# A gated recurrence over 512 steps: the memory scan's row in SBUF instead of PSUM

**Trace summary.** How to read it: one execution, slowest core, us unless ns; L and a number is a source line. 1 busy time by engine, 2 the same in 40 slices (tenths; PEclk the granted TensorE clock), 3 DMA queues, 4 the chain that set the end, 5 groups by cost and what they waited for, 6 DMA issues and landing times.

```text
span 921.4 us, 51961 instructions
## 1 busy us (share of the span) xinstructions
PE 797.6 (87%) x20806; PEld 716.7 (78%) x20806; DVE 526.2 (57%) x2720; ACT 407.6 (44%) x2185; POOL 232.4 (25%) x1046
## 2 busy tenths in 40 slices
PE   3888888888888888888888888888888888888887
PEld 2778777777777777787777777777877777777776
DVE  5555555555555555555555555555555555555555
ACT  3444444444444444444444444444444444444443
POOL 3222222222222222222222222222222222222222
PEclk9555555555555555555555555555555555555555
DMA  2000000000000000000000000000000000000000
GB/s 89 3 11 11 11 11 0 11 11 11 11 11 0 11 11 11 11 3 9 11 11 11 11 0 11 11 11 11 6 6 11 11 11 11 0 11 11 11 6 6
DMA packets 10231, 10.26 MB, mean 11 GB/s; under 512 B 1264, under 2 KB 9712, under 8 KB 10224
## 3 DMA queue, kind: packets, MB, share of 16 engines
q1 hardware_dynamic: 9936, 10.10, 3.4%
q10 hardware_dynamic: 288, 0.07, 0.0%
HBM read 5.97 MB, written 4.19 MB: 11 GB/s over the span
## 4 chain that ended last, share of the span: by engine, by line
PE 60%; DVE 16%; ACT 15%; issue 8%; DMA 1%; SPq 0%; POOL 0%; ACTq 0%; POOLq 0%; DVEq 0%
PE bank_r L484 28%; PE bank_z L484 17%; DVE highs L386 15%; PE bank_c L496 14%; ACT bank_mix L299 10%; ACT bank_mix L292 6%; DMA wi<-w_input 1%; DVE wi L371 0%; DVE tops L327 0%; PE bank_c L443 0%; PE bank_r L443 0%; PE bank_z L443 0%; SPq L186 0%; ACT wi L271 0%; SPq L177 0%
## 5 line engine op out<-in xcount | busy, mean ns | idle before, releaser
L484 PEld LDWEIGHTS bank_r<-highs,ws 128*128 128x128 f16 x4096 | 149.7, 106 | 186.2 <-DVE highs L386 186.2
L484 PE MATMUL bank_r<-highs,ws 128*128 128x8 f16 x4096 | 193.2, 171 | 105.8 <-DVE highs L386 98.9
L243 POOL TENSOR_TENSOR unscaled<-carry,shrink 128x16 f32<-128x16 f32 x512 | 112.7, 220 | 579.4 <-DVE carry L388 579.4
L381 DVE TENSOR_TENSOR_SCAN bank_memory<-reset_row,bank_c 128x48 f32<-128x48 f32 x512 | 133.8, 261 | 216.5 <-ACT reset_row L288 216.5
L303 ACT ACTIVATE carry<-carry 128x16 f32<-128x16 f32 x512 | 115.9, 226 | 240.8 <-DVE carry L388 240.8
L386 DVE TENSOR_TENSOR_SCAN highs<-bank_mix,carry 128x48 f16<-128x48 f32 x512 | 131.5, 257 | 151.6 <-ACT bank_mix L299 151.6
L484 PE MATMUL bank_z<-highs,ws 128*128 128x8 f16 x4096 | 181.7, 168 | 0.0
L288 ACT ACTIVATE reset_row<-bank_r 128x16 f32<-128x16 f32 x512 | 97.8, 191 | 131.6 <-PE bank_r L484 121.7
L484 PEld LDWEIGHTS bank_z<-highs,ws 128*128 128x128 f16 x4096 | 148.9, 104 | 0.0
L496 PE MATMUL bank_c<-pairs,ws 128*128 128x16 f16 x2048 | 143.5, 191 | 0.0
L292 ACT ACTIVATE bank_mix<-bank_z 128x16 f32<-128x16 f32 x512 | 86.0, 168 | 127.0 <-PE bank_z L484 127.0
(11 more groups left out here) (72 smaller groups left out, 815.1 us busy)
## 6 DMA issues: line engine op xcount, KB each, us to landing
X<-x SPq DMA_DIRECT2D x33, 128.0 KB, 2.1
y<-X SPq DMA_DIRECT2D x32, 128.0 KB, 1.7
ws<-w_state SPq DMA_DIRECT2D x2, 384.0 KB, 3.7
wi<-w_input SPq DMA_DIRECT2D x2, 384.0 KB, 5.7
bias<-bias ACTq DMA_DIRECT2D x1, 64.0 KB, 4.3
h_sb<-h ACTq DMA_DIRECT2D x1, 8.0 KB, 3.6
```

The source lines that it names most:

```text
L243: nc.gpsimd.tensor_tensor(unscaled[:, new, :], state(new), state_shrink.broadcast_to([P, G]), ALU.mult).then_inc(unscaled_ready, 1)
L381: nc.vector.tensor_tensor_scan(memory, reset_row[:, :], memory_sums(par, sg), 0.0, ALU.mult, ALU.add).then_inc(memory_ready, 1)
L484: last = nc.tensor.matmul(step_sums(gate, par, sg, o), weights(ws, part, kc, gate, o), half_columns(half, q, kc), start=False, stop=True, ...
```

**Timings so far.**

- time, median of 3: 926.51 us (926.02 to 926.73)
- the profiled execution's own time: 923.56 us
- its span: 921.4 us
- TensorE granted clock, mean: 0.513
- busy: PE: 797.6 us (87%)
- busy: PEld (weight loads): 716.7 us (78%)
- busy: DVE: 526.2 us (57%)
- busy: ACT: 407.6 us (44%)
- busy: POOL: 232.4 us (25%)
- chain that ended last: PE 60%; DVE 16%; ACT 15%; issue 8%

**Reference program.**

```python
def step(h, x_t):
    fused = sigmoid(concatenate([x_t, h]) @ w_W + w_b)
    hidden_state, output_state = split(fused, 2)
    memory_state = x_t @ wx_W + wx_b + hidden_state * (h @ wh_W + wh_b)
    h_new = output_state * h + (1.0 - output_state) * tanh(memory_state)
    return (h_new, h_new)
...
return x + swapaxes(hs, 0, 1)
```

**Patch.** The memory scan writes its row of 128 x 48 fp32 values to a new tile in SBUF, `memory_row`, and the tanh reads every third value there. The PSUM bank keeps its two uses at the start, finding the scales of the weights and the state, and is renamed `bank_scales`. The order of instructions and the waits stay as they were.

```diff
+        memory_row = sb("memory_row", [P, MEMORY * G], fp32)
...
-        bank_memory = pb("bank_memory")
-        memory = bank_memory[:, 0:MEMORY * G]
+        bank_scales = pb("bank_scales")
...
                     act.wait_ge(memory_ready, n * BLOCK + (s + 1))
-                    nc.scalar.activation(mix_row[:, 1::MIX], memory[:, 2::MEMORY], ACT.Tanh, scale=to_one
+                    nc.scalar.activation(mix_row[:, 1::MIX], memory_row[:, 2::MEMORY], ACT.Tanh, scale=to_one
                                          ).then_inc(candidate_ready, 1)
...
                     dve.wait_ge(memory_operands, two_a_step)
-                    nc.vector.tensor_tensor_scan(memory, reset_row[:, :], memory_sums(par, sg), 0.0,
+                    nc.vector.tensor_tensor_scan(memory_row[:, :], reset_row[:, :], memory_sums(par, sg), 0.0,
                                                  ALU.mult, ALU.add).then_inc(memory_ready, 1)
```

More of the change, by code:

```diff
@@ L338, in _ @@
             dve.wait_ge(peaks_turned, 1)
-            nc.vector.tensor_reduce(top_peak[:, :], bank_memory[0:2, 0:P], AX.X, ALU.max).then_inc(peak_steps, 1)
+            nc.vector.tensor_reduce(top_peak[:, :], bank_scales[0:2, 0:P], AX.X, ALU.max).then_inc(peak_steps, 1)
             dve.wait_ge(consts_ready, 2)
@@ L344, in _ @@
             dve.wait_ge(peaks_spread, 1)
-            nc.vector.tensor_scalar(shrink[:, :], bank_memory[:, P:P + 2], 1.0 / LARGEST, None, ALU.mult
+            nc.vector.tensor_scalar(shrink[:, :], bank_scales[:, P:P + 2], 1.0 / LARGEST, None, ALU.mult
                                     ).then_inc(unit_steps, 1)
@@ L452, in _ @@
             pe.wait_ge(peak_steps, TOPS + 4)
-            nc.tensor.matmul(bank_memory[0:2, 0:P], peak_powers[:, :].bitcast(bf16)[:, 1::2], identity[:, :],
+            nc.tensor.matmul(bank_scales[0:2, 0:P], peak_powers[:, :].bitcast(bf16)[:, 1::2], identity[:, :],
                              start=True, stop=True).then_inc(peaks_turned, 1)
             pe.wait_ge(peak_steps, TOPS + 6)
-            nc.tensor.matmul(bank_memory[:, P:P + 2], ones[:, :], apart[:, :], start=True, stop=True
+            nc.tensor.matmul(bank_scales[:, P:P + 2], ones[:, :], apart[:, :], start=True, stop=True
                              ).then_inc(peaks_spread, 1)
```

**Predicted.** The kernel was taken as one chain of 512 dependent steps: +33 ns for the tanh and -10 ns for the scan make +23 ns a step, about +12 us in all, to 938 us, range 925 to 944 us.

**Outcome.** The edit cost 1.0% of the run time.

| | before | after |
|---|---|---|
| time, median | 926.62 us | 936.10 us (935.11 to 936.75) |
| ratio | 1 | 1.0103, 95% interval 1.0085 to 1.0120 |
| span of the traced execution | 921.4 us | 932.9 us |

The median before takes in a fourth execution here. The kernel is 9.5 us slower, 18.5 ns in each of the 512 steps. On the chip of four of the experiments that kernel took 924.31 us, on that of the fifth 926.44 us, so each experiment is given by its ratio to the kernel before on its own chip. The ratios are those on record; they differ from the quotients of the medians by 0.0002 at most.

What follows compares the result with a forecast made beforehand.

Steps and rivals of the forecast that it cites:

- What bounds the kernel: Whole kernel: one chain of 512 dependent steps, about 1.76 us each; memory scan and tanh are links that nothing covers.
- Which input releases the tanh: Tanh on ScalarE: the memory scan sets its start, so a shorter scan is gained in full, a longer tanh lost in full.
- The scan's term: Memory scan on VectorE, now writing SBUF: 4 ns saved by one row, 30 by another, weighted to -10 ns a step.
- The tanh's term: Tanh on ScalarE, now reading SBUF: 35 ns for the source from two rows, entered as about +33 ns a step.
- The way to end faster: Scan saves its full 30 ns, tanh costs 15 ns at most: -15 ns a step, 919 us; chance of faster 0.09.

Runs made afterwards that it cites:

- the fifth: The changed kernel with the two waits ahead of the tanh in the other order, first memory scan, then y: 904.46 us against 926.44 us, ratio 0.9763.

**Why the prediction was right in direction and near in size, and which terms were off.**

**The main cause.** The loss is the tanh's read from SBUF instead of PSUM, on the chain of every one of 512 steps. The tanh went from 168 to 194 ns. With this part of the change alone, the tanh reading a row of zeros in SBUF and the scan still writing PSUM, the kernel took 1.0150 times the time of before (1.0134 to 1.0166). The scan's write to SBUF is a small gain: alone it gave 0.9956 (0.9942 to 0.9969). The product, 1.0105, agrees with the 1.0103 (1.0085 to 1.0120) of the whole change.

**What bounds the kernel: held.** It was read as one chain of steps, in which the memory scan and the tanh are links that nothing covers. Per usual step the tanh's read added 27.0 ns from its start to the start of the next scan, and the scan's write took 7.6 ns from its start to that of the tanh. The sum of 19.4 ns, times 512, is 9.9 us; 9.5 us were measured.

**Which input releases the tanh: held in 15 of 16 steps.** The prediction said that the memory scan does, so that a shorter scan would be gained in full. It took from the first step of a block, where the tanh starts only 0.08 us behind the sigmoid of z, that ScalarE isn't what it waits for in the usual step, at 0.14 us. A usual step is one of the 15 of 16 in which the tanh also waits for GpSimd's addition to the output, y. With the changed kernel's memory scan cut to half its columns (254 to 203 ns) the tanh came 50.5 ns sooner after the scan's start, and the time fell to 0.9853 of that before. In the first step of a block it is the other way: the tanh stands 81.0 ns behind the sigmoid of z before and after the change, so there ScalarE sets the start, and the scan's saving came to only 1.8 ns from scan to tanh. "Gained in full" was one sixteenth too much.

**The scan's term: 10 ns forecast, 7 measured.** Two rows gave 4 and 30 ns, and their weighting gave 10. The scan into `highs`, 257 ns and also begun after idle time, was the better likeness for 254 ns. The scan into `carry`, 231 ns, starts while the one ahead of it is still running, and the changed scan, which also writes fp32 from SBUF and PSUM to SBUF, didn't come near it.

**The tanh's term: 33 ns forecast, 26 measured.** This is the term that was most off. It came from two different instructions, a negating copy from SBUF (226 ns) and the reset sigmoid from PSUM (191 ns), whose difference of 35 ns was put down to the source. The tanh reading neighbouring values of SBUF took 187 ns, 19 more than from PSUM; in steps of 12 bytes 195 ns, 7 to 8 more. So the 27 ns are about 19 for the memory and 7 for the step; what the other 8 of the 35 are was not measured. The two terms were both too large and of opposite sign, so the sum of 23 ns came close to 19, and 938 us to 936.1 us: that the total was off by less than the tanh's term is luck.

**The way to end faster: neither half of it came in its size.** It wanted 30 ns less of scan and at most 15 ns more of tanh; 7 and 26 were measured. The suspicion behind it, that the 35 ns belong in part to the copy, was right for about 8 of them.

The Trainium skill, page "Advanced Engine Details and Errata", section "The Read-Write Bubble", says that on this chip the memories' latency is exposed between ScalarE's and VectorE's instructions, and that "ScalarE is closer to PSUM, VectorE is closer to SBUF". The traces agree on both engines: 19 ns more for ScalarE's read from SBUF, 7 ns less for VectorE's write to it. The balance in this kernel: with the tile in SBUF its ScalarE end costs about three and a half times what its VectorE end gains, 27.0 against 7.6 ns a step, and still two and a half times, 19 ns, without the 12-byte steps.

The same page of the Trainium skill, section "SBUF Cachelines", says that SBUF is read in lines of 16 bytes, and that a read needs at least two hits in a line to hide the access. The 12-byte steps put one or two of the values in a line. The runs agree in direction: 187 ns for neighbouring values, 195 ns in steps of 12 bytes, over 16 values. They don't show how the 7 to 8 ns split among the values.

**What the prediction had in its rows and left lying.** It noted that the tanh starts 0.36 us after the scan's start in the usual step, but 0.30 us where there is no wait for y, and used this only to tell what releases the tanh. So the scan's end alone did not set the tanh's start. These 60 ns are over twice the change's cost in a step. In the usual steps the wait for the scan, written last, is a separate instruction of ScalarE's queue; its record starts 32 ns after the scan's end, and the tanh starts 67 ns later still. With the two waits swapped, so that the one for y is the separate one, the changed kernel took 904.46 us, 0.9763 (0.9734 to 0.9791) of the kernel before. The Trainium skill, page "Perfetto Trace Analysis", section "Identifying Dependency Chains", says that an instruction which waits on several engines may have EventSemaphore instructions ahead of it for the further conditions. The traces agree: 480 such instructions, in just the steps with two waits.

**What to carry to other kernels.**

In this chain of small dependent steps, a tile that ScalarE reads was worth more in PSUM than in SBUF (at 16 values in each of 128 partitions), even though VectorE wrote it a little faster to SBUF. Price each end by an instruction of the same engine that starts the same way (after idle time or behind another), and change one thing at a time between the rows that are subtracted. Ask of each link which of its inputs comes last, by a step in which one of them is missing. Where an instruction waits for two things, look which of the two waits stands as an instruction of its own, and let it be the one that is fulfilled early: that moved 63 ns in each usual step here, about three times the change itself (18.5 ns).

**What was not expected of the hardware.**

- A separate wait in ScalarE's queue costs when it is the one that comes last: 354 ns from the scan's start to the tanh's start, against 295 to 298 ns with that wait on the tanh itself. The same 17 ns instruction with a wait long fulfilled left the tanh as soon as in the steps without it, 81 ns behind the sigmoid of z.
- The tanh's recorded length depends on which of its inputs comes last. Reading the row that the scan has written, it took 189 ns where it starts 81 ns behind the sigmoid of z and the scan has been over for 41 ns or more: in 31 of the 32 first steps of the changed kernel, and in all 480 usual steps with the waits swapped. It took 194 to 197 ns where the scan's end came last. That doesn't hang on the separate wait: in one first step of each of these two kernels the tanh, with the scan's wait on itself, starts only 34 ns after the scan's end, and it took 194 and 197 ns. Why it is so is not shown.
- ScalarE's two sigmoids have the same function and shape, read PSUM and start after idle time, and differ in where they write: 191 ns for the one into `reset_row` in SBUF, 168 ns for the one into `mix_row` in PSUM. These 23 ns look like the price of ScalarE's write to SBUF; no run moved `reset_row` to test it.
- The reset sigmoid and GpSimd's work read 2 ns longer in the trace after than before (191 to 193 and 220 to 222 ns), on code that hadn't changed. Differences of that size between two traces say nothing of a change.
- The granted TensorE clock made no difference to the time of this kernel. The traces of before and after differ in it (span, and mean clock; from 500 to 528 us the granted clock is 0.50, the level of 1.2 GHz, before, and 1.00, 2.4 GHz, after):

```profile
core 0: 921.4 us, clock 0.513
```
```profile
core 0: 932.9 us, clock 1.000
```

  and yet the part of a usual step that holds TensorE's sums (from the start of the scan into `highs` to that of the next reset sigmoid) took 976.1 ns in both, and the 4096 matmuls into `bank_r` read 171 ns in both, before and after:

```profile
L484 PE MATMUL bank_r<-highs,ws 128*128 128x8 f16 x4096 | 193.2, 171 | 105.8 <-DVE highs L386 98.9
```
```profile
L484 PE MATMUL bank_r<-highs,ws 128*128 128x8 f16 x4096 | 192.7, 171 | 116.2 <-DVE highs L386 113.0
```

  The changed kernel took 935.99 us at a mean of 1.000 and 936.75, 936.21 and 935.11 us at 0.51; the kernel before, on one chip, 926.44 us at 1.000 and 926.52 and 926.40 us at 0.51. So the clock is no part of the difference between the two kernels.
